# Layer stage of a decoder kernel: H kept as a running sum in PSUM, statistics of two context blocks in one instruction, and a new order of each engine's work within a visit

**Profile.** The page is one execution under the profiler, slowest core; times in us unless marked ns, Lnnn a source line. Parts: engine busy times, 40 slices in busy tenths (PEclk is TensorE's granted clock), DMA queues, the critical chain, the costliest instruction groups (busy, mean ns, idle before and its releaser), DMA issues. The chain is left out here.

```text
span 1113.4 us, 13362 instructions
## 1 busy us (share of the span) xinstructions
PE 1008.5 (91%) x3535; PEld 531.7 (48%) x3536; DVE 555.8 (50%) x1659; ACT 374.8 (34%) x1016; POOL 448.1 (40%) x567
## 2 busy tenths in 40 slices
PE   6788889999998969799938999999999999999995
PEld 6686555555544435335523444444444444444442
DVE  5645789899987788978982111111111111111111
ACT  2333777778765328748820000000000000000000
POOL 3843465456553010008715433443333333333331
PEclk9878999999999989999958999999999999999998
DMA  7320111110000331003758573464637355373332
GB/s 299 128 86 1 49 49 39 57 39 1 1 1 0 152 114 39 0 1 146 292 220 301 138 228 79 128 180 128 176 77 228 76 137 164 75 226 75 75 76 38
DMA packets 38463, 120.25 MB, mean 108 GB/s; under 512 B 6221, under 2 KB 9352, under 8 KB 38409
## 3 DMA queue, kind: packets, MB, share of 16 engines
q1 hardware_dynamic: 25592, 79.77, 19.6%
q0 software_dynamic: 12816, 39.86, 16.3%
HBM read 82.91 MB, written 36.70 MB: 107 GB/s over the span
## 5 line engine op out<-in xcount | busy, mean ns | idle before, releaser
L2091 PE MATMUL bank<-T,X 128*128 x1184 | 510.0, 594 | 4.4 <-issue 4.4
L2091 PEld LDWEIGHTS bank<-T,X 128*128 128x128 f32 x1184 | 225.5, 191 | 288.2 <-issue 288.2
L2136 DVE TENSOR_SCALAR X<-bank,col_p 128x512 f32<-128x512 f32 x37 | 27.8, 751 | 392.3 <-PE bank L2091 392.3
L2109 ACT ACTIVATE X<-bank,col_p 128x512 f32<-128x512 f32 x37 | 25.4, 687 | 494.4 <-PE bank L2091 494.4
L2045 POOL DMA_INDIRECT X<-x_nrm,col_s x152 | 145.8, 959 | 50.7 <-issue 46.2
L2054 POOL DMA_INDIRECT out_dram<-X,col_d x37 | 60.0, 1622 | 262.9 <-DVE X L2136 246.7
L479 POOL TENSOR_TENSOR rs<-ve,neg_half 128x4 f32<-128x4 f32 x36 | 37.5, 1041 | 116.9 <-DVE ve L960 116.9
L645 PE MATMUL bank<-nat,T 128*128 128x512 f32 x128 | 69.9, 676 | 10.5 <-issue 7.8
L826 ACT ACTIVATE M<-X,T 128x256 bf16<-128x256 f32 x152 | 74.9, 497 | 0.5 <-POOLq L475 0.5
L814 ACT ACTIVATE X<-bank,T 128x512 f32<-128x512 f32 x64 | 43.9, 687 | 58.3 <-PE bank L645 56.7
L1493 DVE STREAM_TRANSPOSE X<-X 128x1024 f32<-128x1024 f32 x39 | 48.4, 1240 | 30.0 <-DMA X<-x_nrm,col_s 27.1
(11 more groups left out here) (339 smaller groups left out, 1442.1 us busy)
## 6 DMA issues: line engine op xcount, KB each, us to landing
T<-in_L_ffn_expert_w_dram SPq DMA_DIRECT2D x8, 4096.0 KB, 17.7
out_dram<-X SPq DMA_DIRECT2D x17, 512.0 KB, 5.6
M<-in_x_dram SPq DMA_DIRECT2D x16, 512.0 KB, 7.2
X<-in_x_dram SPq DMA_DIRECT2D x16, 512.0 KB, 6.4
x_nrm<-H SPq DMA_DIRECT2D x16, 512.0 KB, 3.0
T<-in_ctx_dram SPq DMA_DIRECT2D x9, 512.0 KB, 3.8
X<-x_nrm,col_s POOLq DMA_INDIRECT x152, 3.8
X<-in_ctx_dram SPq DMA_DIRECT2D x4, 512.0 KB, 7.0
```

The source lines that it names most:

```text
L2091: mm = nc.tensor.matmul(bank[2 * u + n][:, :], xgt[u][:, k, :], Tf[:, ds(odd * D + (k * N + n * BANK), BANK)], start=(k == 0), stop=(k == ...
```

**Timings so far.**

| | before |
|---|---|
| time, median of three runs | 1115.56 us |
| time of the profiled execution | 1115.22 us |
| its span | 1113.4 us |
| TensorE, busy | 1008.5 us (91%) |
| VectorE, busy | 555.8 us (50%) |
| ScalarE, busy | 374.8 us (34%) |
| GpSimd, busy | 448.1 us (40%) |
| first and last update of H by z (start) | 97.7 and 345.7 us |

**Computes.**

```python
# x: (8, 256, 1024); 4 layers, width DIM = 128, DFF = 512
h = einsum('blv,dv->bld', layernorm(x), Win) + bin
for each layer:
    y = silu(layernorm(h, ln1_w, ln1_b))
    y = sconv(y, pr + 1j*pi, lr + 1j*li)      # a complex recurrence along the sequence, real part
    h = h + y * scl
    y = layernorm(h, ln2_w, ln2_b)
    y = silu(einsum('bld,fd->blf', y, w1) + b1)
    h = h + einsum('blf,df->bld', y, w2) + b2
x = x + einsum('bld,vd->blv', layernorm(h, lnl_w, lnl_b), Wout) + bout

# second block: of the 256 rows of ctx_4096 (8, 256, 1024), the mask takes the
# k = 154 largest for each of the 1024 columns
_, topk_idx = top_k(moveaxis(channel_map, 1, 2), k)
mask = zeros(...).at[b_idx, l_idx, topk_idx].set(1.0)
...                                            # masked max and mean, a convolution, a gate
# third block: top 2 of 8 experts (1024 x 1024) for each token
```

**Modification.** Each chunk has a PSUM bank of its own (banks 0 to 3) in which H is a running sum over all layers: H goes in once by an identity product, and then each z and each product with w2 is added on top. ScalarE writes H and its square to SBUF from that bank after z (`middle`) and after the feed-forward (`last`), with the bias b2 summed over the layers so far; VectorE's addition is gone. The two normalisations share one bank for their broadcasts, and the variances lie in the banks of the hidden products. One statistics instruction reads two context blocks interleaved, so that its even half is one block and its odd half the other, and the aggregation is gone; the constants take the factor of the square root of S. In all four queues the pieces of a slot stand in another order.

```diff
-        PER_SIGN = math.sqrt(2 * math.pi) * math.exp(GUESS * GUESS / 2) / (2 * S)
+        PER_SIGN = math.sqrt(2 * math.pi) * math.exp(GUESS * GUESS / 2) / (2 * S) / math.sqrt(S)
+        GUESS /= math.sqrt(S)
...
-        st_c, mv_c = in_sel(KD, 6), in_sel(KD, 2)
+        st_c = in_sel(KD // 2, 2, 3)
+        mean_c, dev_c = (st_c.rearrange("p a b c -> p (a b) c")[:, :, n] for n in (1, 2))
...
-        BC1, BC2, ZB, OB, HD, SMALL, TURN = 0, 1, 2, 3, (4, 5), 6, 7
+        HB, BC, HD, TURN = (0, 1, 2, 3), 6, (4, 5), 7
+        EMB, EMB_BC, EARLY_VAR = 3, 2, 1
...
         def var_at(v, first):
-            at = (0 if first else 2 * TPC) + (v % 2) * TPC
-            return bank[SMALL][:, at:at + TPC]
+
+            return bank[HD[0] if not first else EARLY_VAR if v < 3 else HD[1]][:, 0:TPC]
+
+        def h_bank(v):
+            return bank[HB[v % CH]][:, :]
+
+        def bias_so_far(v, out_):
+
+            layer = v // CH if out_ else v // CH - 1
+            return layer_par[:, layer, B2:B2 + 1] if layer >= 0 else 0.0
...
                 def first_threshold(b):
                     e = b % 2
-                    pool.wait_ge(c_mean, b * KD + KD)
-                    chain(dev[e], mv_c[:, :, 1], pos_half[:, 0:KD], ALU.pow)
+                    pool.wait_ge(c_stat, (b + 1) * KD // 2)
+                    chain(dev[e], dev_c, pos_half[:, 0:KD], ALU.pow)
                     scaled(t_0[e], dev[e], GUESS, None, ALU.mult)
-                    chain(t_0[e], t_0[e], mv_c[:, :, 0], ALU.subtract)
+                    chain(t_0[e], t_0[e], mean_c, ALU.subtract)
                     chained(t0_set)
...
                 for s in range(FIRST, SLOTS_END):
-                    if 0 <= s + 4 < CH:
-                        power_x(s + 4)
                     if s < -1:
                         for m in range(*((0, 4), (4, 7), (7, 8))[s + 4]):
                             doubled(1 << m)
@@ -564,16 +573,18 @@
                         second_threshold(starts(s, 4))
                     if starts(s, 5) is not None:
                         last_threshold(starts(s, 5))
+                    if 0 <= s + 4 < CH:
+                        power_x(s + 4)
                     if 0 <= s + 1 < VISITS:
                         turn_out(s + 1)
                     if 0 <= s < VISITS:
                         power(s, ve2, rt2)
-                    if 0 <= s + 2 < VISITS:
-                        turn_in(s + 2)
                     if s == 0:
                         second_threshold(0)
                     if starts(s, 2) is not None:
                         first_threshold(starts(s, 2))
+                    if 0 <= s + 2 < VISITS:
+                        turn_in(s + 2)
...
                     ln_pow(pool, 0, t)
 
@@ -600,41 +611,48 @@
                     pe.wait_ge(sq1, v + 1)
                     if v >= 1:
                         pe.wait_ge(ve1, v)
-                    if 3 <= v < VISITS + 3:
-                        pe.wait_ge(ve2, v - 2)
-                    if v >= 1:
-                        pe.wait_ge(b1_set, min(max(v - 2, 0) // CH, NL - 1) + 1)
+                    else:
+                        pe.wait_ge(wo_set, 4)
+                    if v == 3:
+                        pe.wait_ge(emb_tpev, 2 * NT)
+                    if v >= CH:
+                        pe.wait_ge(hid_act, (v - CH + 1) * FT)
                     variance(v, True, var1)
 
                 def spread_first(v):
                     pe.wait_ge(rt1, v + 1)
                     if v >= 1:
                         pe.wait_ge(yn1, v)
-                    else:
-                        pe.wait_ge(wo_set, 4)
-                    spread(v, BC1, bc1)
+                    if v >= 3:
+                        pe.wait_ge(yn2, min(v - 2, VISITS))
+                    spread(v, BC, bc1)
 
                 def var_second(v):
                     pe.wait_ge(sq2, v + 1)
-                    pe.wait_ge(ve1, v + 3)
+                    if v >= 1:
+                        pe.wait_ge(hid_act, (v - 1) * FT + 3)
+                    else:
+                        pe.wait_ge(emb_tpev, 2 * NT)
                     variance(v, False, var2)
 
                 def spread_second(v):
                     pe.wait_ge(rt2, v + 1)
-                    if v >= 1:
-                        pe.wait_ge(yn2, v)
-                    spread(v, BC2, bc2)
+                    pe.wait_ge(yn1, v + 3)
+                    spread(v, BC, bc2)
 
                 def z(v):
                     pe.wait_ge(cs_set, v // CH + 1)
                     pe.wait_ge(a_back, v + 1)
                     pe.wait_ge(b_back, v + 1)
-                    if v >= 1:
-                        pe.wait_ge(h_mid, v)
+                    if v >= CH:
+                        pe.wait_ge(h_out, v - CH + 1)
                     else:
+                        pe.wait_ge(emb_ev, v + 1)
+                        pe.wait_ge(ve1, 3 if v == 1 else 1)
                         pe.wait_ge(e_bcs, CH)
-                    nc.tensor.matmul(bank[ZB][:, :], cs[v // CH % 2], chunk(a_buf, v), start=True, stop=False)
-                    nc.tensor.matmul(bank[ZB][:, :], cs[v // CH % 2], chunk(b_buf, v), start=False, stop=True).then_inc(z_mm, 1)
+                        nc.tensor.matmul(h_bank(v), ident[:, :], chunk(H, v), start=True, stop=True)
+                    nc.tensor.matmul(h_bank(v), cs[v // CH % 2], chunk(a_buf, v), start=False, stop=False, skip_group_check=True)
+                    nc.tensor.matmul(h_bank(v), cs[v // CH % 2], chunk(b_buf, v), start=False, stop=True, skip_group_check=True).then_inc(z_mm, 1)
 
                 def hidden(v):
                     pe.wait_ge(w1_s, v // CH + 1)
@@ -642,18 +660,17 @@
                     for t in range(FT):
                         if v * FT + t >= 2:
                             pe.wait_ge(hid_act, v * FT + t - 1)
+                        if t == 1:
+                            pe.wait_ge(ve1, v + 4)
                         nc.tensor.matmul(bank[HD[t % 2]][:, :], w1s[v // CH % 2][:, t * P:(t + 1) * P], chunk(yn, v), start=True, stop=True).then_inc(hid_mm, 1)
 
                 def back(v, first, last):
                     if first == 0:
                         pe.wait_ge(w2_set, v // CH + 1)
-                        if v >= 1:
-                            pe.wait_ge(h_out, v)
                         pe.wait_ge(h_mid, v + 1)
-                        nc.tensor.matmul(bank[OB][:, :], ident[:, :], chunk(H, v), start=True, stop=False)
                     for t in range(first, last):
                         pe.wait_ge(hid_act, v * FT + t + 1)
-                        mm = nc.tensor.matmul(bank[OB][:, :], w2c[v // CH % 2][:, t, :], hid[:, v % 2, t, :], start=False, stop=(t == FT - 1))
+                        mm = nc.tensor.matmul(h_bank(v), w2c[v // CH % 2][:, t, :], hid[:, v % 2, t, :], start=False, stop=(t == FT - 1), skip_group_check=True)
                     if last == FT:
                         mm.then_inc(o_mm, 1)
...
                     if step == 2:
                         pe.wait_ge(w1_u, p + 1)
-                        pe.wait_ge(ve1 if p == 0 else ve2, max(CH * p, 1))
+                        turn_free()
                         for t in range(FT):
-                            mm = nc.tensor.matmul(bank[SMALL][:, 32 + t:33 + t], w1u[:, t * P:(t + 1) * P], layer_par[:, p, LN2B:LN2B + 1], start=True, stop=True)
+                            mm = nc.tensor.matmul(bank[TURN][:, t:t + 1], w1u[:, t * P:(t + 1) * P], layer_par[:, p, LN2B:LN2B + 1], start=True, stop=True)
                         mm.then_inc(b1_mm, 1)
+                        in_turn[0] = [(b1_set, p + 1)]
...
@@ -748,32 +766,29 @@
                         for n in range(2):
                             mm = nc.tensor.matmul(bank[n][:, :], block_par[:, 2:3].to_broadcast([P, P]), wo_t[:, n * BANK:(n + 1) * BANK], start=True, stop=True)
                         mm.then_inc(bo_mm, 1)
+                    for p, step in prepared(s - 1):
+                        if p > 0:
+                            prepare(p, step)
                     if 0 <= s - 1 < VISITS:
                         hidden(s - 1)
                     if 0 <= s + 2 < FINAL:
                         spread_first(s + 2)
-                    if 0 <= s - 1 < VISITS:
-                        back(s - 1, 0, 2)
                     if 0 <= s < VISITS:
                         var_second(s)
                     if 0 <= s - 1 < VISITS:
-                        back(s - 1, 2, FT)
+                        back(s - 1, 0, 2)
                     if b0 is not None:
                         fill(b0, 2 * h0)
-                    for p, step in prepared(s):
-                        if p > 0 and step == 2:
-                            prepare(p, step)
+                    if 0 <= s - 1 < VISITS:
+                        back(s - 1, 2, FT)
                     if 0 <= s < VISITS:
                         spread_second(s)
+                    if b0 is not None:
```

(155 more changed lines are left out.)

**Estimate beforehand.** The prediction took the order of VectorE's queue in the layer stage as the bound: 1115.6 less 22.4 us of VectorE's work plus 2.4 given back for ScalarE in the chain, 1095.6, so 1096 us, range 1082 to 1108.

**Outcome.** Run time went down by 2.3%.

The kernel with the change took 1089.55 us (1088.27 to 1091.52), the kernel before 1115.56 us: 0.9774 of it, with a 95% interval of 0.9762 to 0.9787, or 26.0 us less. The profiled execution took a span of 1087.9 us, against 1113.4.

The account below looks back on a forecast made before the run.

Parts of the forecast that it names:

- the order of VectorE's queue as the bound of a visit: Layer stage, sixteen visits: VectorE's in-order queue sets the time, some 15.4 us of work and 1.1 of gaps a visit.
- Off VectorE 22.4 us: Layer stage: VectorE loses 1.57 us in each of thirteen slots (20.4) and 0.68 in the last three (2.0).
- 0.28 for the statistics of a visit: VectorE, per visit: four statistics of 0.413 us (1.65) become two over 512 elements at 0.686 (1.37).
- the interleaved reading of two pieces of a context block: VectorE's statistics: interleaved reading, forecast as of two blocks, is taken at a contiguous one's price, 0.686 us each.
- The new order opens as many gaps as it closes: Layer stage: gaps taken back and gaps opened, as one bank serves both normalisations, were let cancel.
- 2.4 us are given back: Layer stage: ScalarE now sits in the chain from z to H, a loss of 0.15 us in a visit.
- The stages behind start as much earlier: Stages after the layer stage: they start earlier by as much as the layer stage gains.
- The way to the other side: Layer stage: in-order, fuller ScalarE becomes the chain, each of sixteen visits a microsecond longer, 1132 us; slower given 0.08.

**Why the prediction was right in its number and wrong in its reasons.**

The time was forecast at 1096 us (1082 to 1108) and came out at 1089.55, ratio 0.9774 (0.9762 to 0.9787). In what follows the layer stage is cut at the slots of the program: the first slots until the first context block has been counted (154.0 us before, 142.2 after), then twelve full slots (190.6 and 184.6), then the last slots up to the row work (51.8 and 43.6). The main cause of the 26.0 us is the new order of the four queues together with what the change takes off VectorE, and neither half carries it. The order alone, on the kernel before, took 1104.75 us; the running sum, H written by ScalarE and the paired statistics, with the old order, took 1114.89 us, a ratio of 1.0005 (0.9993 to 1.0018), which is no gain. Against the kernel before timed beside them (1115.06 and 1115.29) the two alone gave 10.3 and 0.4 us, and both at once 26.0. That only both together give it is measured; why the parts need the new order is read from the waits and in part argued. The number was met partly by luck, as errors of opposite sign stood beside each other.

- *The forecast took the order of VectorE's queue as the bound of a visit, 15.4 us of work and 1.1 of gaps, because it was 94% busy.* This step failed. At the ends of the pipeline VectorE was far from busy (92.19 of the first 154.0 us and 37.57 of the last 51.8), and there the order alone shortened the visits. In the old order, with all the parts of the change and so 9.05 us less for VectorE in twelve full slots (165.66 against 174.71 us busy), these slots lasted 190.6 us, as before. A queue that is busy for 92% of a stretch (174.71 of 190.60) need not set its length, if what is taken off comes back in front of its waits: in these slots its waits for variances and broadcasts grew from 7.2 to 14.9 us. Part of that may come from the parts themselves, as both broadcasts now share a bank and TensorE waited 6.5 us for VectorE to read variances out of the hidden products' bank, a wait that the kernel before does not have; less work for VectorE with the old banks was not run. In the new order the queue does count: the full slots fell from 190.8 to 184.6 us when the parts were added to it.
- *Off VectorE 22.4 us: 0.681 for each addition of z, 0.153 for each aggregation, 0.28 for the statistics of a visit.* The mechanism showed in the new order only, and the size was too high. VectorE's busy time fell by 17.1 us. A duration reaches into the next instruction: the addition of 0.68 us at 345.71 is followed by the next at 346.31, so it held the queue for 0.60, and eight aggregations of 0.153 show as 0.64 together, not 1.22. That the interleaved reading of two pieces of a context block (two of its eight parts of 128 columns) costs as much as a contiguous one held: 686 ns each. With the statistics of one piece at a time put back, aggregations included, the kernel took 1099.33 us, 9.8 more.
- *The new order opens as many gaps as it closes.* This step, a term put at nothing, failed as well: VectorE's gaps up to the row stage fell by 8.9 us. The last slots, where the work on VectorE fell by 0.7 us, became 8.2 us shorter (51.8 to 43.6), and 6.6 came with the order alone, in an execution that was 4 us faster than that kernel's median. VectorE had idled 3.31 and 2.67 us in front of a broadcast and a variance with four masks and four removals behind them in its queue; with these in front, 0.95 us was left. The first slots gave 11.8 us, and 8.1 with the order alone.
- *2.4 us are given back as ScalarE sits in the chain from z to H.* The sign was wrong in the new order. With VectorE writing H again, in the kernel after the change, and ScalarE squaring it from SBUF, the time was 1109.03 us, 19.5 more. Up to the row stage VectorE was busy for 11.3 us more, and its gaps grew by 8.6 where the forecast had them shrink by 2.4. Two things can make these gaps, and the run does not separate them: the new order computes z last, and VectorE waited 19.9 us for it at the head of its slot; and ScalarE waited 35.6 us for VectorE's H before its square, where it had waited 12.6 us for z. ScalarE had the room to take the write over: 148.77 of 184.6 us busy in the full slots.
- *The stages behind start as much earlier.* That held: the first row statistics start 26.0 us earlier (396.4 to 370.4), and the median fell by 26.0.
- *The way to the other side: ScalarE, fuller, becomes the chain, 1132 us.* It did not come about: the kernel became faster, and ScalarE's waits for hidden products fell from 56.7 us to 17.9 between 80 and 400 us.

So the sum came within 7 us (1096 against 1089.55): it took 22.4 us for the work where 17.1 came, and for the gaps 2.4 us of loss where 8.9 us of gain came. Up to the row stage VectorE was busy for 304.5 of 396.4 us before and 287.4 of 370.4 after, so the gaps were 91.9 and 83.0 us.

VectorE's order alone makes the kernel slower, 1117.61 us (a ratio of 1.0026 to 1.0061): its last slots shrink by 7.3 us, but its waits for variances rise from 10.2 to 25.5 us, and the full slots grow by 7.1. The other queues have to change with it; which of the three carries most of that was not separated. TensorE's mean granted clock, a mixture of its levels of 2.4 and 1.2 GHz where it is under 1.00, also differs in the last slots, 0.94 before and 1.00 after; with the parts alone it was 0.93 and with the order alone 1.00. With VectorE writing H again it was 0.96, and the last slots were as short as with the order alone (45.1 and 45.2 us), so the full clock is not what makes them short; in the full slots a clock of 1.00 with the order alone, against 0.97 before, went with the same 190.8 and 190.6 us. What share of the 6.6 to 8.2 us the clock has is open.

**What to carry to other kernels.**

In a software pipeline over several in-order queues, price the work taken off a busy engine only after looking at what stands behind each of its waits: work removed in front of a wait can return as idle time, as here (9.05 us less work, the same 190.6 us). Put work that is ready between the instruction that starts another engine's chain and the one that needs its result, in the queues together: here one reordered queue alone merely asked earlier for what the others delivered late, and cost 0.4%. Give the copying of a result out of PSUM to an engine whose queue has room for the wait. Look at the fill and the drain of the pipeline by themselves: here 20.0 of the 26.0 us came from the first and the last slots.

**What the runs showed of the hardware.**

- A profiled duration is longer than the time for which the instruction holds its queue, by 0.08 us on VectorE (0.68 long, 0.60 to the next start) and 0.1 us on ScalarE (0.69 and 0.59, below). For an aggregation of 0.153 us that is about half: eight show as 0.64 us together. The Trainium skill, page Perfetto Trace Analysis, section Optimizing Scalar/DVE Operations, says that a part of the profiled latency overlaps with the next instruction; the trace agrees.
- ScalarE's square from PSUM took 597 ns where the bias is a constant and 687 ns where it is a column in SBUF. The view by source of L820, kernel after (ns least, median and greatest, first and last start):

```profile
L820 ACT ACTIVATE nat<-bank,layer_par x12: 687/687/687, 162.3 to 328.9; 128x512 f32<-128x512 f32 x12
L820 ACT ACTIVATE nat<-bank x4: 575/597/597, 101.7 to 141.3; 128x512 f32<-128x512 f32 x4
```

ScalarE's timeline of the kernel after, where the second instruction starts 0.59 us after the first:

```profile
237.16 0.69 ACT L820 ACTIVATE nat<-bank,layer_par 128x512 f32<-128x512 f32 x1
237.75 0.68 ACT L821 ACTIVATE H<-bank,layer_par 128x512 f32<-128x512 f32 x1
```

For the constant against the column the Trainium skill, page ScalarE: Activation LUTs, section What ACT_TABLE_LOAD costs, states about 93 ns more for a column operand; the trace agrees with 90 (687 - 597).
- VectorE's write of H from PSUM shows the same: 692 ns with a constant bias and 750 ns with a column (medians, with VectorE writing H in the kernel after).
- One statistics instruction over two interleaved pieces, with a stride of 256 elements between neighbours, costs what a contiguous one of 512 elements costs (686 and 686 ns). Its two halves of three numbers are read as the two pieces' own mean and sum of squared deviations, so that the kernel needs no aggregation.
